# The short matmul of zeros between the step weights and the second convolution left out

## The edit

The call `keep_warm(1)` behind `step_weights()` is taken out. The other matmuls of zeros stay.

```diff
             step_weights()
-            keep_warm(1)
             pe.wait_ge(cw_ready, 2)
             pe.wait_ge(ld_small, 16)
             pe.wait_ge(rows_zero, 5)
```

## The computation

```python
x = deformable_conv(x, ...)          # offsets from a 3x3 convolution, bilinear samples, 3x3 weights
x = silu(batchnorm(x))               # end of layer 0: the map x1, 16 images of 32 x 16 x 16

# layer 1, its first branch (the second convolution of the kernel)
xi, z = jnp.split(x1_nhwc @ in_w.T, 2, axis=-1)
xc = silu(dwconv2d(xi, conv_w, conv_b))
proj = einsum('bgcl,gdc->bgdl', four_orders(xc), xproj_w)
dts = softplus(einsum('bgrl,gcr->bgcl', proj[:, :, :8], dt_w) + dt_b)   # step sizes
ys = selective_scan(xs, dts, -exp(Alog), Bs, Cs, D)                     # 4 orders, then a second branch
# ... gate, layer norm, residual; then two attention layers over the 256 pixels
```

## Where the time went without the edit

| what | before |
|---|---|
| time, median of 3 runs | 77.05 us (77.03 to 77.09) |
| the profiled execution: its own time | 77.01 us |
| the profiled execution: span of the core shown | 75.2 us (74.6 to 75.2 over the cores) |
| PE busy | 66.9 us, 89% |
| DVE, ACT, POOL busy | 56.5, 49.3, 24.8 us |
| PE's share of the chain that ended last | 58% |
| matmuls of zeros (L433) in the whole kernel | 14, busy 5.7 us |

### Its profile

How to read it: one execution, slowest core, us unless ns; L and a number is a source line. 1 busy time by engine, 2 the same in 40 slices (tenths; PEclk the granted TensorE clock), 3 DMA queues, 4 the chain that set the end, 5 groups by cost and what they waited for, 6 DMA issues and landing times.

```text
span 75.2 us, 1314 instructions; the slowest of 8 cores (74.6 to 75.2 us)
## 1 busy us (share of the span) xinstructions
PE 66.9 (89%) x436; PEld 43.6 (58%) x436; DVE 56.5 (75%) x108; ACT 49.3 (66%) x102; POOL 24.8 (33%) x49
## 2 busy tenths in 40 slices
PE   5999698889999999996999979979999998997940
PEld 2355476445463587764785738758875774755510
DVE  4407797897898195989999999999996288268720
ACT  1562899989832718999899994969940468229500
POOL 7930026488998403080000023134312005003200
PEclk9999999999999999999999999999999999999998
DMA  1879999950000000044440000000000000000001
GB/s 11 230 156 288 305 255 179 215 80 0 0 0 0 4 9 0 0 94 108 105 105 10 0 0 0 0 4 0 9 0 0 0 0 0 0 0 0 0 0 35
DMA packets 2902, 4.14 MB, mean 55 GB/s; under 512 B 880, under 2 KB 2448, under 8 KB 2768
## 3 DMA queue, kind: packets, MB, share of 16 engines
q1 hardware_dynamic: 2704, 4.00, 23.2%
q10 hardware_dynamic: 192, 0.06, 0.3%
HBM read 3.21 MB, written 0.07 MB: 44 GB/s over the span
## 4 chain that ended last, share of the span: by engine, by line
PE 58%; DVE 12%; issue 12%; ACT 10%; POOL 3%; POOLq 1%; DVEq 0%
PE PSUM L636 7%; PE PSUM L512 6%; PE PSUM L433 5%; DVE HST L1149 5%; PE PSUM L485 4%; PE PSUM L838 3%; PE PSUM L476 3%; PE PSUM L792 3%; PE PSUM L614 3%; PE PSUM L820 3%; PE PSUM L596 2%; DVE MN L1192 2%; PE PSUM L446 2%; PE PSUM L830 2%; DVE HC L1160 2%
## 5 line engine op out<-in xcount | busy, mean ns | idle before, releaser
L1149 DVE TENSOR_TENSOR_SCAN HST<-DA,DBX 128x512 f32<-128x512 f32 x10 | 12.4, 1236 | 0.5 <-ACT DA L949 0.3
L1083 DVE TENSOR_TENSOR MB<-PSUM,WX 128x1024 f32<-128x1024 f32 (+1 forms) x10 | 10.8, 1115 | 1.6 <-ACT WX L871 1.1
L636 PE MATMUL PSUM<-HC,WIDE 128*128 128x256 f32 x40 | 10.2, 382 | 0.0
L614 PE MATMUL PSUM<-BC,SELBC 128*128 128x256 bf16 x40 | 6.8, 273 | 1.4 <-DVE DBX L1135 0.5
L636 PEld LDWEIGHTS PSUM<-HC,WIDE 128*128 128x128 f32 x40 | 6.9, 190 | 1.0 <-DVE HC L1165 0.2
L333 POOL TENSOR_TENSOR HS<-AB,HS 64x256 f16<-64x256 f32 x7 | 4.6, 673 | 6.6 <-DVE HS L1073 6.3
L1135 DVE TENSOR_TENSOR DBX<-PSUM,U 128x512 f32<-128x512 f32 x10 | 6.7, 667 | 0.0
L433 PE MATMUL PSUM<-WARM 128*128 128x512 bf16 x14 | 5.7, 524 | 0.9 <-POOL WARM L309 0.9
L1160 DVE TENSOR_TENSOR HC<-HST,PSUM 128x512 f32<-128x512 f32 x9 | 6.1, 676 | 0.0
L871 ACT ACTIVATE WX<-PSUM 128x512 f32<-128x512 f32 x9 | 5.3, 592 | 1.1 <-PE PSUM L476 0.7
L614 PEld LDWEIGHTS PSUM<-BC,SELBC 128*128 128x128 f16 x40 | 3.3, 97 | 4.5 <-DVE HC L1160 1.2
(11 more groups left out here) (197 smaller groups left out, 147.9 us busy)
## 6 DMA issues: line engine op xcount, KB each, us to landing
WIDE<-in_wide SPq DMA_DIRECT2D x1, 1216.0 KB, 9.9
SMALLW<-in_small SPq DMA_DIRECT2D x1, 416.0 KB, 11.5
DTG<-DT SPq DMA_DIRECT2D x6, 64.0 KB, 2.0
U<-UP SPq DMA_DIRECT2D x6, 64.0 KB, 2.0
SELBC<-in_selbc SPq DMA_DIRECT2D x1, 256.0 KB, 11.5
FIRST<-in_first SPq DMA_DIRECT2D x1, 252.0 KB, 3.3
SELXY<-in_selxy SPq DMA_DIRECT2D x1, 192.0 KB, 3.6
SELPH<-in_selph SPq DMA_DIRECT2D x1, 192.0 KB, 3.9
```

Source lines behind the costliest of these rows:

```text
L614: mm = pe.matmul(bank(to)[:, j * L:(j + 1) * L], SELBC[:, SJ * t + SU * u + j, :], scan_order(BC[:, g, :], g), start=True, stop=True)
L636: mm = pe.matmul(to, WIDE[:, W_SUMC if g < NG else W_SUMH, :], scan_order(HC[:, n % 2, j, :], g), start=(n == 0 and j == 0), stop=last)
L1083: dve.tensor_tensor(MB[:, t % M_RING, chs[0]:chs[1], :], bank(HAT_BANKS[t % 2] + 1, 2).rearrange("p (c n) -> p c n", c=NC2)[:, chs[0]:chs[ ...
L1149: dve.tensor_tensor_scan(HST[:, i, :, :].rearrange("p s n -> p (s n)"), DA[:, n % DA_RING, :, :].rearrange("p s n -> p (s n)"), DBX[:, i, ...
```

## Expected

The prediction took one chain as the bound: gather, X1P, second convolution, XK, then table load, step sizes and scans. Taking the matmul of zeros off it gave 77.05 - 0.26 = 76.79 us, predicted as 76.80, range 76.68 to 76.98.

## On the chip

New time over old: 0.9959, so close to no change.

| | before | changed |
|---|---|---|
| time, median | 77.07 us (6 runs) | 76.79 us (6 runs: five of 76.73 to 76.82, one of 346.11) |
| ratio of the changed kernel to before, 95% interval | | 0.9959 (0.9945 to 0.9973) |
| start of X1P to start of XK | 3.63 us | 3.33 us |
| start of X1P to start of the last VectorE addition | 47.53 us | 47.24 us |
| matmuls of zeros | 14 | 13 |

The account below looks back on a forecast made before the run.

Parts of the forecast that it names:

- forecast shift of 0.26 us: First product of the second convolution on TensorE: starts 0.26 us earlier without the matmul of zeros, and XK with it.
- The matmul holds the first product back, and hides less than 0.1 us of real waiting: TensorE before the second convolution: the 0.32 us matmul of zeros is on the chain, covering under 0.1 us of waiting.
- The first product can start at about 25.58 us: Second convolution on TensorE: X1P's first half is there at about 25.5 us, so the product moves from 25.84 to 25.58.
- The next three products follow 0.62 us behind and are not stopped by the second half of X1P: Second convolution: next three products move from 26.46 to 26.20 us; X1P's second half is there at 26.01.
- Everything behind XK moves along: From XK onward: XK begins at about 28.23 us instead of 28.49, and everything behind depends on it and moves too.
- A later wait for something that does not move: Later in the kernel: a wait set by something fixed, such as a transfer, would make the gain smaller; no separate chance.
- The clock stays at its full level: TensorE at the convolution: clock stays 1.00; a fall to 1.2 GHz would give 79.44 us (slower by over 0.2%: 0.06).

## Looking back

### Why the prediction was right

The prediction said 76.80 us; the kernel took 76.79. That the two agree to 0.01 us is in part luck, since the forecast shift of 0.26 us was a little small. The main cause of the outcome is the one it named: TensorE works in order, the matmul of zeros was a piece of the chain between the gather and the second convolution, and without it XK starts 0.30 us earlier behind X1P (3.33 us against 3.63).

- **The matmul holds the first product back, and hides less than 0.1 us of real waiting.** Right, and shown by runs. With the same matmul moved behind the convolution the kernel took 76.85 us, ratio 0.9968 (0.9954 to 0.9983), and XK stood 3.34 us behind X1P. With two of them it took 77.24 us, and XK stood 3.85 us behind X1P: the second one cost 0.22 us with nothing hidden. With one of 256 columns in place of 512, XK stood 3.53 us behind X1P. What is left to wait for once the matmul is out is small: the matmul's weight load had begun at 25.51 us, and that of the first product now begins at 25.54.
- **The first product can start at about 25.58 us, so the shift is 0.26 us.** The size was a little low; the traces show 0.29 to 0.30. The 25.58 us were worked out from GpSimd, which waits for the same half of X1P and starts at 25.61 us in both kernels. TensorE begins its weight load for the first product at 25.54 us, 0.07 us before GpSimd starts. The matmul record of this product does start at 25.57 us, as predicted, but in this one place that is 0.03 us behind its weight load, where before it was 0.01. Weight load to weight load, 25.83 before against 25.54 after, the shift is 0.29 us. A waiter on another engine gives an upper bound of when data is ready, not the time itself.
- **The next three products follow 0.62 us behind and are not stopped by the second half of X1P.** They are not stopped, and the distance holds from weight load to weight load: 26.16 us is 0.62 us behind 25.54. From matmul record to matmul record it is 0.59 us (26.16 - 25.57), which is why XK moved by 0.30 and not by 0.26 us. The second half is there at 26.01 us. With two matmuls of zeros, where the second half had been there for over 0.6 us by then, the distance was 0.62 us as well (26.05 to 26.67). The profile names ScalarE's X1P as the releaser of that weight load, but by these times it was only the last event before it, not what set its time.
- **Everything behind XK moves along.** Right to 0.01 us: the last VectorE addition starts 47.24 us behind X1P instead of 47.53. A later wait for something that does not move, which the prediction held possible, is not there.
- **The clock stays at its full level.** Right. The granted clock is 1.00 from 25.5 to 30 us, and TensorE is busy over the whole stretch as the profile counts it. The Trainium skill, "TensorE: Matmul & The Clock Gate", section "What's actually happening", names two levels, 1.2 GHz after idleness and 2.4 GHz when busy; this trace agrees as far as it goes, with 1.00 all through the stretch and no idleness that the profile counts.

Of the 0.30 us, the columns are about 0.21: taking 256 of the 512 away moved XK from 3.63 to 3.53 us behind X1P, and adding 512 moved it to 3.85. The Trainium skill, "TensorE: Matmul & The Clock Gate", section "Back-to-back issue gap", gives N / 2.4 + 2.5 ns at the full clock for an isolated matmul of N columns, by which 512 columns are an estimated 216 ns; the 0.22 us of the added matmul agree.

The remaining 0.1 us does not scale with the columns, and it is not a price of the instruction: moved between two products of the full 128*128 array, the matmul took 0.21 us (27.91 to 28.12), and the second of two in a row delayed the first product by 0.22. At its first place one matmul took 0.32 us from its weight load to the next one, so some 0.11 us were paid once. Less the 0.03 us by which the first product now begins later than the matmul of zeros did, that gives the 0.29 us.

What differs there is the shape of the tile: the full array of the matmul of zeros stood between the step weights (tile 32*64) and the first product (tile 64*128), and without it TensorE changes the shape once and not twice. The convolution of the kernel before shows a like step without any matmul of zeros. The timeline of core 7, the matmuls from 26.35 to 26.50 us, then the weight loads from 24 to 30 us:

```profile
26.16 0.38 PE L593 MATMUL PSUM<-X1P,CW 64*128 64x256 f32 x1
26.46 0.48 PE L596 MATMUL PSUM<-X1P,CW 128*128 128x256 f32 x1
```

```profile
25.51 0.10 PEld L433 LDWEIGHTS PSUM<-WARM 128*128 128x128 bf16 x1 [0.17 <-issue]
25.83 0.29 PEld L593 LDWEIGHTS PSUM<-X1P,CW 64*128 64x128 f32 x2 [0.23 <-issue]
26.46 1.16 PEld L596 LDWEIGHTS PSUM<-X1P,CW 128*128 128x128 f32 x6 [0.33 <-issue]
27.65 0.41 PEld L598 LDWEIGHTS PSUM<-X1Q,CW 128*128 128x128 f32 x2
28.08 0.41 PEld L676 LDWEIGHTS PSUM<-X1P,SMALLW 128*128 128x128 f32 x2
28.51 0.41 PEld L677 LDWEIGHTS PSUM<-X1P,SMALLW 128*128 128x128 f32 x2
```

Where the shape stays 128*128, two passes of 256 float32 columns take 0.43 us from weight load to weight load (27.65, 28.08, 28.51), 0.215 each. The last pass of the first product, in tile 64*128, starts at 26.16 us, and the next matmul with its weight load, in tile 128*128, only at 26.46: 0.30 us, some 0.09 more. The Trainium skill, "TensorEngine Tiling (Array Packing)", section "Key Properties", says that a change of the tiling mode drains TensorE. Both places fit that; no run changed the tile shape alone, so that the change of shape is the reason was not shown.

### What to carry to other kernels

A filler matmul, one that computes nothing and only keeps TensorE busy, costs nothing only where TensorE would wait longer than it runs: compare its start and end with the moment at which the next product's operand is ready, not with how busy the engine is on average. Here the operand was ready at the latest 0.03 us behind the filler's start, so nearly all of its 0.32 us was on the chain. With the same filler directly behind the last product that the next engine waits for, the traces show practically all of the gain (XK 3.34 us behind X1P, against 3.33 without the filler), and the medians 0.20 of 0.28 us. A filler may also cost more than its columns where its tile shape differs from that of the matmuls around it: here 0.1 us more, though the shape as the cause was not shown. When the moment of readiness is read from another engine that waits for the same data, take it as the latest possible one.

### What the runs showed of the hardware

The same matmul of 512 bf16 columns took 0.32 us between two matmuls of smaller tiles and 0.21 us between two of the full array. Two of them in a row at the first place took 0.55 us (25.50 to 26.05), so the 0.1 us more is paid once and not for each. And an activation's result was there for TensorE before another engine that waited for it had started: TensorE's weight load began at 25.54 us, GpSimd's operation on the same half of X1P at 25.61.
